# A routed two-layer block on one core: four late W2 loads, earlier first ranks and slots, and two up products in a row

### What is the reference?

```python
# x [1250, 512]; src, dst: 41,250 edges
def _L0_gnn_ref(x, wc, wn, bias, edge_index):
    alpha, beta = x @ wc, x @ wn
    sums = segment_sum(beta[dst], src)
    counts = segment_sum(ones_like(src), src)
    return alpha + sums / counts[:, None] + bias

def _L0_ffn_ref(x, Wr, br, W1, b1, W2, b2):      # 8 experts, all sizes 512
    probs = softmax(x @ Wr + br)
    G, idx = max(probs), argmax(probs)
    h1 = relu(einsum('nh,ehf->nef', x, W1) + b1)
    eo = einsum('nef,efh->neh', h1, W2) + b2
    return G[:, None] * eo[n, idx]

x = x + _L0_gnn_ref(_layernorm(x), wc, wn, bias, edges)
x = x + _L0_ffn_ref(_layernorm(x), Wr, br, W1, b1, W2, b2)
```

### What was edited?

The beta tiles now lie over w1s and the first four experts' W2, where they lay over five experts' W2 before. W2 of experts 4 to 6 is loaded before the sums, that of expert 7 (its home overlaps rows of X) once four blocks of rows are stored, that of expert 0 at half the last sums, 1 and 2 when the rows of stage 0 have landed and most of the last low sums are done, and 3 after the sums. The first ranks are issued two blocks into the second high sums (before: after all of them), the first slots three blocks into the low sums of the eighth block (before: after all ten). In first_units the experts of the first stages are worked out ahead of unit_f (that part is not in the cut). VectorE's norm of stage 0 moves into the norm of the eighth block and that of stage 1 behind that of the ninth. Stage 0 takes its copied W1 from w2s and stage 1 from w1s; stage 1's turned rows go through bankC to a tile of their own, and its product to bankA[1]. So up(0) and up(1) follow each other, with the turns, routers and joins of the last two blocks between their parts. GpSimd gathers two rows fewer ahead of the b2 rows, and gathers the rest between the stores of results. down(1) moves ahead of xs_turn(3), and up(3) ahead of xs_turn(4).

```diff
@@ -162,15 +162,21 @@
 
 
         OH = P + WC
+        W = KC * H
         with nc.sbuf_tensor("beta", [P, 2, NT, H], f32r) as beta:
-            with nc.sbuf_tensor("ring", [P, TPC, OH], bf16) as ring:
-                with nc.sbuf_tensor("lists", [P, 4 * ETP], f32) as lists:
-                    pass
-
-
-        W1_LATE = -(-(2 * NT * H + 4 * ETP + TPC * OH // 2 - NEXP * KC * H) // (KC * H))
-        W2_LATE = -(-2 * NT * H // (KC * H))
-        w2_sb = sb("w2_sb", [P, NEXP * KC * H], f32)
+            pass
+        W2_LATE = -(-2 * NT * H // W) - 1
+        w2x = sb("w2x", [P, NEXP * W + NT * ROW], f32)
+        w1s = w2x[:, 0:W]
+        w2_sb = w2x[:, W:W + NEXP * W]
+        xrow = w2x[:, NEXP * W:NEXP * W + NT * ROW]
+        X = xrow.rearrange("p (i c) -> p i c", i=NT)
+
+
+        with nc.sbuf_tensor("ring", [P, TPC, OH], bf16) as ring:
+            with nc.sbuf_tensor("lists", [P, 4 * ETP], f32) as lists:
+                pass
+        W1_LATE = -(-(4 * ETP + TPC * OH // 2) // W)
         w1_sb = sb("w1_sb", [P, NEXP * KC * H], f32)
...
 
-            return X[:, 0, :] if j == 0 else carved_row if j == 1 else spare_row[:, :] if j == 2 else rows[:, j - R1, :]
+            return first_row if j == 0 else carved_row if j == 1 else spare_row[:, :] if j == 2 else rows[:, j - R1, :]
+
+        def up_bank(j):
+
+            return bankA[1] if isinstance(j, int) and j == 1 else bankB
+
+        def xT_of(j, par):
+
+            return second_xT if isinstance(j, int) and j == 1 else (bias_b, xT)[par][:, :]
...
@@ -397,31 +408,39 @@
             sp.wait_ge(s("lists_checked"), 1)
             for e in range(W1_LATE, NEXP):
                 sp.dma_start(w1v[:, e], W1[e].rearrange("(k p) n -> p k n", p=P)).then_inc(s("w1_loaded"), 16)
+
+            def load_w2(e):
+                sp.dma_start(w2v[:, e], W2[e].rearrange("(k p) n -> p k n", p=P)).then_inc(s("w2_loaded"), 16)
+            for e in range(W2_LATE, NEXP - 1):
+                load_w2(e)
             sp.wait_ge(s("tiles_done"), NT * NG)
 
             def after_ring():
 
                 for e in range(W1_LATE):
                     sp.dma_start(w1v[:, e], W1[e].rearrange("(k p) n -> p k n", p=P)).then_inc(s("w1_loaded"), 16)
-                for e in range(W2_LATE, NEXP):
-                    sp.dma_start(w2v[:, e], W2[e].rearrange("(k p) n -> p k n", p=P)).then_inc(s("w2_loaded"), 16)
+
+            def load_last():
+
+                sp.wait_ge(s("first_rows"), 64)
+                load_w2(NEXP - 1)
             sp.wait_ge(s("flag_ready"), 1)
             slow = sp.value_load(flag_i[0:1, 0:1], min_val=0, max_val=1 << 30)
-
-            def load_w2(e):
-                sp.dma_start(w2v[:, e], W2[e].rearrange("(k p) n -> p k n", p=P)).then_inc(s("w2_loaded"), 16)
             def rest():
 
                 sp.wait_ge(s("y_stored"), 16 * R)
 
             with sp.If(slow == 0):
                 after_ring()
+                load_last()
                 sp.wait_ge(s("sums_half"), 1)
-                for e in range(NT * H // (KC * H)):
-                    load_w2(e)
+                load_w2(0)
+                sp.wait_ge(rows_got[0], 16)
+                sp.wait_ge(s("sums_late"), 1)
+                load_w2(1)
+                load_w2(2)
                 sp.wait_ge(s("sums_done"), NT)
-                for e in range(NT * H // (KC * H), W2_LATE):
-                    load_w2(e)
+                load_w2(3)
                 rest()
             with sp.Else():
 
...
                                             bounds_check=last_node, oob_is_err=False).then_inc(s("y_stored"), 16)
-                pool.wait_ge(s("rows_stored"), 16 * FIRST)
+                pool.wait_ge(s("first_rows"), 64)
+                pool.wait_ge(s("rows_stored"), 64)
                 pool.wait_ge(s("nodes_ready"), 1)
                 for j in range(R1):
                     gather_rows(j)
-                pool.wait_ge(s("last_rows"), 16 * (NT - FIRST))
+                pool.wait_ge(s("last_rows"), 32)
                 pool.wait_ge(s("nodes_ready"), 2)
-                for j in range(R1, AHEAD):
+                for j in range(R1, R1 + 2):
                     gather_rows(j)
                 pool.wait_ge(s("exp_rows"), 4)
                 for j in range(2):
                     gather_b2(j)
-                for j in range(AHEAD, R):
+                for j in range(R1 + 2, R1 + LEAD):
                     gather_rows(j)
                 for j in range(R):
                     store_result(j)
                     if j + 2 < R:
                         gather_b2(j + 2)
+                    if j + R1 + LEAD < R:
+                        gather_rows(j + R1 + LEAD)
 
             with pool.If(slow == 0):
                 rest()
...
                     own = [expert_of(2 * j + h) for h in range(2)]
-                    wait_for(act, s("h_done"), j)
-                    n = KC * H // 2 if j == 1 else KC * H
-                    nc.scalar.copy(w1s[:, 0:n], w1_sb[:, bass.ds(own[1] * (KC * H), n)]).then_inc(s("w1s_ready"), 1)
+                    if j >= 2:
+                        act.wait_ge(s("h_done"), j)
+                    nc.scalar.copy(w2s if j == 0 else w1s, w1_sb[:, bass.ds(own[1] * W, W)]).then_inc(s("w1s_ready"), 1)
                     return own
 
-                act.wait_ge(s("rows_stored"), 16 * FIRST)
+                act.wait_ge(s("first_rows"), 64)
+                act.wait_ge(s("rows_stored"), 64)
                 act.wait_ge(s("w1_loaded"), 16 * NEXP)
                 act.wait_ge(s("experts_ready"), 1)
                 own = w1_copy(0)
                 if fast:
-                    second_norm(NT - 2, "last_rows")
+                    act.wait_ge(s("sums_half"), 1)
+                later = w1_copy(1)
+                if fast:
+                    root2(NT - 2)
+                    keep_x1(NT - 2)
+                act.wait_ge(s("bias_added"), NT)
                 xs_evac(0)
                 if fast:
+                    root2(NT - 1)
+                    xT2_copy(NT - 2)
+                    store_rows(NT - 2, "last_rows")
                     parts_copy(NT - 2)
-                    second_norm(NT - 1, "last_rows")
+                    keep_x1(NT - 1)
+                    xT2_copy(NT - 1)
+                    store_rows(NT - 1, "last_rows")
+                xs_evac(1)
+                if fast:
                     parts_copy(NT - 1)
-                later = w1_copy(1)
-                xs_evac(1)
                 relu(0, own).then_inc(s("hT_ready"), 1)
                 xs_evac(2)
                 act.wait_ge(s("shift_ready"), 1)
...
@@ -1098,12 +1146,11 @@
 
                 h_evac(0)
                 dve.wait_ge(s("experts_ready"), 1)
-                half_w1(1)
+                first_left()
                 xs_norm(2)
                 choose(PAIRED, 2)
                 add_hot(PAIRED)
                 V.tensor_tensor(shifted[:, :, :], logit[:, :, :], over_exp(top[:, :]), ALU.subtract).then_inc(s("shift_ready"), 1)
-                dve.wait_ge(s("last_rows"), 16 * (NT - FIRST))
...
@@ -1231,13 +1278,14 @@
                     second_norm(i, c)
                 choose(NT - 4, 1)
                 add_hot(NT - 4)
+                two_counts(NT - 2)
                 first_units()
-                two_counts(NT - 2)
                 first_nodes()
                 graph_out(NT - 2)
-                second_norm(NT - 2, c, first_left)
+                second_norm(NT - 2, c, lambda: xs_norm(0))
                 graph_out(NT - 1)
-                second_norm(NT - 1, c, lambda: xs_norm(0))
+                second_norm(NT - 1, c)
+                xs_norm(1)
                 choose(NT - 3, 1)
...
@@ -1538,10 +1588,12 @@
                 def up(j, par, inside=None):
                     e = expert_of(j)
 
-                    pe.wait_ge(s("w1s_ready"), 1 if isinstance(j, int) and j == 0 else j + 2)
+                    pe.wait_ge(s("w1s_ready"), j + 1)
+                    if isinstance(j, int) and j == 1:
+                        pe.wait_ge(s("x1_ready"), NT)
                     pe.wait_ge(s("xs_out"), j + 1)
                     for c in range(KC):
-                        last = both(bankB, xT_of[par], e * (KC * H), w1_sb, w1s, c, c + 1)
+                        last = both(up_bank(j), xT_of(j, par), e * W, w1_sb, w2s if isinstance(j, int) and j == 0 else w1s, c, c + 1)
                         if c == KC - 1:
                             last.then_inc(s("h_done"), 1)
...
                     second_turn(NT - 1)
-
-                def last_router():
-                    router(NT - 1)
-
-                def last_join():
+                    xs_turn(1)
+
+                def join_ninth():
                     pe.wait_ge(s("counts_read"), NT // 2)
                     join(NT - 1)
 
+                pe.wait_ge(s("experts_ready"), 1)
                 if fast:
-                    warm(bankB, 6)
-                    second_turn(NT - 2)
-                    pe.wait_ge(s("xT2_ready"), NT - 1)
```

(121 more changed lines are left out.)

5 lines of the change are left out of this document (4 added, 1 removed).

### What did one profiled run look like?

How to read it: one execution, slowest core, us unless ns; L and a number is a source line. 1 busy time by engine, 2 the same in 40 slices (tenths; PEclk the granted TensorE clock), 3 DMA queues, 4 the chain that set the end, 5 groups by cost and what they waited for, 6 DMA issues and landing times.

```text
span 340.3 us, 7392 instructions
## 1 busy us (share of the span) xinstructions
PE 315.0 (93%) x2014; PEld 175.0 (51%) x2015; DVE 222.2 (65%) x826; ACT 195.4 (57%) x545; POOL 68.8 (20%) x67
## 2 busy tenths in 40 slices
PE   8999999999999999899999949966989999999990
PEld 3557566576666657677777623332233344333330
DVE  4999999999999961656566663674164444444340
ACT  3979879789789877553444233652244444555520
POOL 1210000000000006700000120067553323333321
PEclk9999999999999999999999998999899999999997
DMA  7930099200000000860101695036622112111110
GB/s 222 371 101 0 9 364 387 106 0 0 0 0 0 1 0 2 303 255 33 63 33 62 216 364 194 0 91 185 193 100 77 52 53 62 52 62 47 60 53 5
DMA packets 16922, 35.54 MB, mean 104 GB/s; under 512 B 1798, under 2 KB 2602, under 8 KB 16894
## 3 DMA queue, kind: packets, MB, share of 16 engines
q1 hardware_dynamic: 11694, 21.77, 18.1%
q0 software_dynamic: 3616, 10.61, 10.4%
q10 hardware_dynamic: 1584, 2.84, 2.3%
HBM read 30.01 MB, written 6.30 MB: 107 GB/s over the span
## 4 chain that ended last, share of the span: by engine, by line
PE 69%; DVE 8%; POOL 5%; issue 5%; DMA 3%; POOLq 0%; ACT 0%; DVEq 0%; ACTq 0%
PE bankB L1532 13%; PE bankA L1415 13%; PE bankA L1532 10%; PE bankA L1352 8%; PE bankB L1377 7%; PE bankC L1396 7%; POOL mid L475 4%; DVE ring L839 2%; PE bankC L1561 2%; DMA xrow<-node_rows,node_i 2%; PE bankT L1523 2%; PE bankR L1335 1%; PE bankT L1442 1%; DMA result<-mid,out_i 1%; PE bankR L1450 1%
## 5 line engine op out<-in xcount | busy, mean ns | idle before, releaser
L839 DVE TENSOR_SCALAR ring<-tabs,lists 128x280 bf16<-128x280 f16 x330 | 79.3, 283 | 1.1
L557 ACT ACTIVATE ring<-tabs,lane_half 128x128 bf16<-128x128 f16 x208 | 65.8, 394 | 0.1
L1415 PE MATMUL bankA<-beta,lhs 128*128 128x512 f32 x200 | 53.4, 406 | 0.0
L1532 PE MATMUL bankA<-w_sb,part 128*64 x112 | 50.4, 593 | 0.3 <-issue 0.3
L1534 PE MATMUL bankA<-xrow,part 128*64 128x512 f32 x112 | 50.5, 592 | 0.0
L1352 PE MATMUL bankA<-ring 128*128 128x280 bf16 (+27 forms) x603 | 46.3, 229 | 0.7 <-DVE ring L839 0.5
L685 ACT ACTIVATE part<-bankC,b1T 128x64 f32<-128x64 f32 x112 | 24.6, 328 | 35.0 <-PE bankC L1561 34.1
L694 ACT COPY xrow<-w_sb 128x2048 f32 (+1 forms) x14 | 25.8, 1841 | 32.5 <-PE bankB L1534 26.4
L1352 PEld LDWEIGHTS bankA<-ring 128*128 128x128 bf16 x603 | 40.2, 97 | 3.9 <-DVE ring L839 1.2
L1415 PEld LDWEIGHTS bankA<-beta,lhs 128*128 128x128 f32 x200 | 35.3, 188 | 6.3 <-issue 0.2
L1377 PE MATMUL bankB<-w_graph,xT 128*128 128x512 f32 x80 | 37.0, 605 | 0.0
(11 more groups left out here) (219 smaller groups left out, 444.1 us busy)
## 6 DMA issues: line engine op xcount, KB each, us to landing
w_sb<-in_L_ffn_W SPq DMA_DIRECT2D x16, 1024.0 KB, 10.9
node_rows<-xrow ACTq DMA_DIRECT2D x10, 257.0 KB, 3.1
xrow<-in_x SPq DMA_DIRECT2D x9, 256.0 KB, 8.0
w_graph<-in_L_gnn_wn SPq DMA_DIRECT2D x4, 256.0 KB, 4.7
w_graph<-in_L_gnn_wc SPq DMA_DIRECT2D x1, 1024.0 KB, 7.5
tabs<-tables POOLq DMA_DIRECT2D x1, 380.0 KB, 6.8
bias_b<-in_L_gnn_bias POOLq DMA_DIRECT2D x1, 256.0 KB, 4.7
result<-mid,out_i POOLq DMA_INDIRECT x14, 3.5
```

The source lines that it names most:

```text
L557: last = nc.scalar.activation(ring[:, r, 0:P], iota16[:, 0:P], ACT.Sign, scale=-1.0, bias=lane_half[:, bass.ds(i * TPC + r, 1)])
L839: last = V.tensor_scalar(ring[:, r, P:OH], iota16[:, :], key[:, bass.ds(i * TPC + r, 1)], 1.0 if r in on_act else 2.0, ALU.is_equal, ALU.mult)
L1415: last = mm(bankA[par][:, :], lhs[:, par, d, :], beta[:, a, d, :], start=d == 0 and a == 0, stop=True, skip_group_check=True)
L1532: mm(bank[0:U, :], tokens[:, c * P:c * P + U], own[:, bass.ds(at + c * H, H)], start=c == 0, stop=c == KC - 1, skip_group_check=True)
```

### What were the times without the change?

| | |
|---|---|
| median time of three | 342.37 us |
| the profiled execution, its own time | 342.19 us |
| its span in the profile | 340.3 us |
| PE busy | 315.0 us (93%) |
| VectorE busy | 222.2 us (65%) |
| ScalarE busy | 195.4 us (57%) |
| GpSimd busy | 68.8 us (20%) |
| mean granted TensorE clock | 0.985 |

### What happened to the run time?

The edit saved 2.8% of the run time.

The changed kernel takes 331.43 us (median of five, 330.84 to 334.67) against 341.94 us (341.45 to 343.61) of the kernel before on the same chip: a ratio of 0.9716, 95% interval 0.9661 to 0.9771. A second series gave 331.60 against 342.10 us, ratio 0.9698 (0.9662 to 0.9734). The profiled execution of the first series took 334.42 us with a span of 332.6 us, one of the longer ones; a second profile of the same kernel, from the second series, is of an execution of 330.75 us with a span of 328.9 us, nearer the median.

What follows compares the result with a forecast made beforehand. PE was taken to bound the expert stages from about 247 us on, so gains lie between the sums and there: 5.5 + 2 + 4.5 + 1 - 2 = 11 us, giving about 331 us, range 326 to 337.

Steps and rivals of the forecast that it cites:

- The early chain: Ahead of up(0): gather near 192 us, rows near 196, first up product near 198.5, not 204.16; 5.5 us gained.
- 2 us were set aside for waits: Subtracted: PE's wait for slots inside the sums (0.5 us), and up(0), up(1) waiting for last norms and copies (1.5 us).
- The idle time of the two later windows: PE's idle 2.4 and 3.1 us nearly all saved, as rows arrive while down(1) or up(3) runs: 4.5 us.
- The wait for the first stored result: VectorE, held until 245.99 us by that store, is freed by moving gathers behind the stores: 1 us.
- The products at half speed: Half-speed products at the first up product and in the later window should mostly go: about 2 of 3 us.
- The rival that would have made the kernel slower: Stage 0's gather lands near 199.7 us, later gathers slip 4 us: about 344 us; chance of slower 0.04.

### Why was the prediction right, and which of its steps was not?

The forecast of 331 us (326 to 337) met the measured 331.4 us. The main cause was not its largest term, the earlier start of the first up product (5.5 us). Two reorderings make most of the gain: PE runs down(1) ahead of the turn of stage 3 and up(3) ahead of the turn of stage 4, and GpSimd stores each result before it gathers rows that are needed much later. Put alone into the kernel before (with one semaphore for each stage's rows, which GpSimd's order needs), they took it from 341.57 to 335.01 us, 6.0 us by the ratio; the prediction had 4.5 + 1 = 5.5 us for what they do. All the rest of the change, without them, was worth 1.5 us (339.66 us), though it holds everything that starts the first up product earlier; on top of the two orders it was worth 3.7 to 4.3 us more. Two profiles of the changed kernel are used below: the first has a span of 332.6 us at a mean granted clock of 0.984, the second 328.9 us at 0.994.

- The early chain (gather near 192, rows near 196, first up product near 198.5, so 5.5 us gained) was right as a mechanism and as a size: the gather was issued at 191.62, the rows' norm began at 196.71 and the first up product at 198.90 us, 5.3 us earlier.
- The weakest step is what becomes of these 5.5 us, of which 2 us were set aside for waits, all of them ahead of or inside the first two up products. In the second profile they were down to 4.1 us at the first down product and to 3.6 us when the gathers of the later stages were issued, about what 5.5 - 2 says; in the first they were down to 2.5 and 0.3 us, as the first products of up(0) and much of down(0) ran at half speed there. The wait that took part of them was not the one named for up(0) and up(1): PE was busy for all of the 8.1 us from 198.9 to 207. PE, with two up products in a row, reaches the first down product before VectorE has chosen the last blocks' experts and copied W2, and waits 1.61 us. The copy was also tried ahead of the choice: the last W2 load was then waited for until 210.88 us, and the kernel became 3.0 us slower. And the prediction did not see that the head start depends on the orders: with the old orders kept, PE waits 3.56 and 2.83 us before the turned rows of stages 3 and 4, and 1.5 us are left by the ratio.
- The idle time of the two later windows (4.5 us expected from rows that arrive while PE still has down(1) or up(3) to run) did go: in the first profile PE is busy 6.92 of the 7 us from 222 to 229 and 7.71 of the 8 us from 229 to 237, where it was busy 4.64 and 4.85 before, so the idle time fell by 5.1 us (from 5.5 to 0.4). That PE has work left at that moment was right; earlier rows were not needed for it, since with the two orders alone the gathers are issued at the old time (222.88 us against 223.32), and PE is still busy for 7.97 of the 8 us from 222 to 230, where it was busy for 5.30.
- The wait for the first stored result (1 us expected) was mis-sized: PE's wait before stage 3's hidden rows was 0.98 us and is 1.43 us, or 0.92 in the second profile. VectorE's own wait for the store did go, from 7.16 us to none in the first profile, where it waits for PE's product instead, and to 2.77 us in the second. And the step matters more than its term says, as a condition: with PE's order alone the store was issued at 242.51 us, VectorE was held for 10.34 us and PE for 8.50 us, and the kernel took 344.18 us, slower than before. With GpSimd's order alone it took 341.32 us, no difference.
- The products at half speed (2 of 3 us expected back) came out both ways. In the first profile two stretches at a lower clock remain (0.81 at 195 to 204 us, and down(0) at 1.06 us a product), in the second none does, and that profile is 3.7 us shorter. In the second series the median of the mean granted clock rose from 0.981 to 0.992, an estimated 3.9 us of full-speed time. The Trainium skill, "TensorE: Matmul & The Clock Gate", section "Loop structure matters more than you think", states that a long wait between matmuls lets PE go cold, so that the next ones run at half rate. The traces agree: after the idle 8.50 us of the kernel with PE's order alone, a product took 1.06 us and not 0.59.
- That 5.5 + 2 + 4.5 + 1 - 2 met the time so closely is in part luck. By the estimate from the clock, the return of clock was worth 3.9 us and not 2, and all the rest 6.6 us and not 9: two errors that cancel. No run took the clock away as a cause, so this split is an estimate.

The rival that would have made the kernel slower, the first gather landing late inside the eighth block's norm and every later step with it, did not come: the rows were there by 196.7 us, 5.1 us after the issue.

### What carries over to other kernels?

A head start on one engine's list is worth only what the next meeting of lists lets through: follow marks (first product, issue of the next gathers, first steady stage) through both traces, and see at which mark the difference stands. Where an engine with a fixed list waits for data in flight, first look for work behind the wait that needs nothing of it; here that moved a few calls and gave 6.0 us, where the new homes of W2 and all that goes with them gave 1.5 us by themselves and about 4 us on top of it. And an order on one engine can need an order on another: a store that frees a buffer must not stand behind gathers that nobody waits for yet, or the time won elsewhere is waited away at its semaphore.

### What did the runs show of the hardware that had not been expected?

Runs of the same program differ by whether PE meets a stretch at the lower clock: the changed kernel's spans are 328.9 us at a mean clock of 0.994 and 332.6 us at 0.984, with the same 1.61 us wait ahead of down(0), after which the products stayed at 0.64 and 0.59 us in one and slowed to 1.06 us in the other. The last load of a burst can be seen by its waiter after the rate has fallen: with VectorE's copy of stage 0's W2, and its wait for the loads, placed ahead of the choice of experts, the core moved 386 GB/s from 207 to 208 us, 173 GB/s in the next microsecond, 14 GB/s from 209 to 210 and nothing after it, and VectorE passed its wait for the loads at 210.88.
